# Group 0's input in two transfers by sequence pairs, with the first pair's taps ahead and five zero products before the first wait

### What is the reference?

```python
idx = jnp.arange(248)[:, None] + jnp.arange(8)[None, :]
windows = x[:, idx, :]                                   # 64 x 248 x 8 x 128
W = W_k.reshape(8, 128, 64)
h = jax.nn.relu(jnp.einsum('blfd,fd,fdk->blk', windows, filt, W) + b_k)
h = h + attn(layernorm(h))                               # RWKV recurrence over the tokens
h = h + ffn(layernorm(h))                                # top 2 of 8 experts
```

### What does the change do?

Group 0's `x` is no longer split into even and odd steps of all four sequences, but into the first two sequences (both kinds of steps, 2048 bytes in a row of each partition instead of 512) and the last two. Part 2 of group 0 starts on the first pair alone with two taps; behind a wait for the second transfer, the second pair's taps alternate with the first pair's remaining ones. Five products of a zero tile (256 columns each) stand ahead of the wait for the first weights; they go into unused columns of group 1's banks.

```diff
-            sp.dma_start(Q[0].xT[:, :, 0, :], x[0][:, :, 0, :]).then_inc(x_even, 16)
-            sp.dma_start(Q[0].xT[:, :, 1, :], x[0][:, :, 1, :]).then_inc(x_loaded[0], 16)
+            sp.dma_start(Q[0].xT[:, 0:2], x[0][:, 0:2]).then_inc(x_half, 16)
+            sp.dma_start(Q[0].xT[:, 2:4], x[0][:, 2:4]).then_inc(x_loaded[0], 16)
...
-            def conv(q, part, taps):
+            def conv(q, part, taps, lead=()):
...
-                    pe.wait_ge(*((S[q]["x_summed"], nth(q, "x_summed")) if part == 0 else (x_even, 16) if q == 0 and part == 2 else (x_loaded[q], 16)))
+                    pe.wait_ge(*((S[q]["x_summed"], nth(q, "x_summed")) if part == 0 else (x_half, 16) if 0 in lead else (x_loaded[q], 16)))
...
-                for f in taps:
-                    for a in range(2):
-                        data = (...)[part]
-                        last = mm(...)
+                order = [(f, a) for f in taps for a in range(2)]
+                if lead:
+                    order = [(f, 0) for f in lead] + [p for f in taps for p in ((f, 1), (f + len(lead), 0)) if p[0] < count]
+                for f, a in order:
+                    if lead and (f, a) == (0, 1):
+                        pe.wait_ge(x_loaded[q], 16)
+                    data = (...)[part]
+                    last = mm(...)
...
             pe.wait_ge(zeroed, 1)
+            for k in range(5):
+                keep_warm(1, k % BANKS, FILL)
             pe.wait_ge(first_loaded, 16)
-            conv(0, 2, range(0, 3))
-            conv(0, 2, range(3, 5))
+            conv(0, 2, range(0, 5), range(0, 2))
...
             def sum_x(q):
                 if q == 0:
-                    dve.wait_ge(x_even, 16)
+                    dve.wait_ge(x_half, 16)
                 dve.wait_ge(x_loaded[q], 16)
```

More of the change, by code:

```diff
@@ L142, in audio_tower @@
                                                          "edge_built", "halved", "turned_over", "halves_turned", "late_built", "bases_built", "seated", "stored"))
-        x_even = ctx.enter_context(nc.semaphore("x_even"))
+        x_half = ctx.enter_context(nc.semaphore("x_half"))
         x_loaded = [ctx.enter_context(nc.semaphore(f"x_loaded{q}")) for q in range(QUADS)]
@@ L426, in conv @@
                 at = (0, 0, T)[part]
-                for f in taps:
-                    for a in range(2):
-                        data = (t.x_sum[:, 2 * a:2 * a + 2, :], t.xT[:, 2 * a:2 * a + 2, 1, :], t.xT[:, 2 * a:2 * a + 2, 0, :])[part]
-                        last = mm(bank(q, 2 + (part > 0))[dup[a], at:at + T].rearrange("p (b n) -> p b n", b=2), wconv[:, 7, :] if part == 2 and f == 4 else w[:, f, :],
-                                  data[:, :, f:f + T // 2], start=(f == 0), stop=(f == count - 1), skip_group_check=True)
+                order = [(f, a) for f in taps for a in range(2)]
[4 more added lines that the diff above has]
+                        pe.wait_ge(x_loaded[q], 16)
+                    data = (t.x_sum[:, 2 * a:2 * a + 2, :], t.xT[:, 2 * a:2 * a + 2, 1, :], t.xT[:, 2 * a:2 * a + 2, 0, :])[part]
+                    last = mm(bank(q, 2 + (part > 0))[dup[a], at:at + T].rearrange("p (b n) -> p b n", b=2), wconv[:, 7, :] if part == 2 and f == 4 else w[:, f, :],
+                              data[:, :, f:f + T // 2], start=(f == 0), stop=(f == count - 1), skip_group_check=True)
                 if part != 2 and count - 1 in taps:
```

### What did one profiled run look like?

The page is one execution under the profiler, slowest core; times in us unless marked ns, Lnnn a source line. Parts: engine busy times, 40 slices in busy tenths (PEclk is TensorE's granted clock), DMA queues, the critical chain, the costliest instruction groups (busy, mean ns, idle before and its releaser), DMA issues.

```text
span 137.0 us, 6089 instructions; the slowest of 8 cores (134.3 to 137.0 us)
## 1 busy us (share of the span) xinstructions
PE 118.1 (86%) x2774; PEld 80.8 (59%) x2774; DVE 73.6 (54%) x155; ACT 67.1 (49%) x128; POOL 39.1 (29%) x68
## 2 busy tenths in 40 slices
PE   0099998999998999899898797869899999999980
PEld 0066675353365558688787576743656357795660
DVE  0350124969989887852423565575854853461450
ACT  4100254698965585345434351368357766435600
POOL 8103040525453410000000404003078000798330
PEclk9999999999999999999999999999999999999999
DMA  3770000500022000000000000000000000000004
GB/s 106 177 269 7 0 5 0 170 5 0 0 65 100 2 7 5 0 5 5 5 5 5 5 5 0 5 5 0 5 0 5 0 0 7 5 5 0 5 5 153
DMA packets 2090, 3.94 MB, mean 29 GB/s; under 512 B 144, under 2 KB 1168, under 8 KB 2064
## 3 DMA queue, kind: packets, MB, share of 16 engines
q1 hardware_dynamic: 2064, 3.55, 8.3%
HBM read 3.02 MB, written 0.52 MB: 26 GB/s over the span
## 4 chain that ended last, share of the span: by engine, by line
PE 74%; DVE 9%; ACT 7%; DMA 4%; issue 2%; POOL 1%; SPq 0%; DVEq 0%; ACTq 0%
PE psum L748 11%; PE psum L430 10%; PE psum L735 10%; PE psum L387 8%; PE psum L595 4%; DMA late<-in_x 4%; PE psum L611 3%; PE psum L462 3%; PE psum L558 2%; PE psum L439 2%; PE psum L776 2%; PE psum L762 1%; PE psum L671 1%; PE psum L472 1%; PE psum L658 1%
## 5 line engine op out<-in xcount | busy, mean ns | idle before, releaser
L332 POOL TENSOR_TENSOR st<-st,minus_half 128x8 f32<-128x8 f32 x6 | 10.3, 1712 | 54.6 <-DVE st L1245 54.6
L349 POOL TENSOR_TENSOR kT<-kT,early 128x512 f32<-128x512 f32 x12 | 15.1, 1275 | 18.2 <-DVE early L1425 17.9
L1101 ACT ACTIVATE early<-psum,rest 128x512 f32<-128x512 f32 x24 | 15.3, 690 | 3.8 <-PE psum L735 3.8
L735 PE MATMUL psum<-staged_hats,w_up 64*64 64x512 f32 x128 | 16.8, 605 | 0.1
L1425 DVE TENSOR_TENSOR early<-psum,conv_sum_gate 128x512 f32<-128x512 f32 x14 | 9.7, 690 | 10.9 <-PE psum L748 9.6
L748 PEld LDWEIGHTS psum<-rest,early 128*64 128x64 f32 x384 | 12.1, 138 | 5.7 <-issue 4.0
L748 PE MATMUL psum<-rest,early 128*64 128x64 f32 x384 | 13.3, 224 | 0.2 <-DVE kT L1425 0.2
L430 PE MATMUL psum<-late,w_step 128*64 128x248 f32 x32 | 5.6, 498 | 6.6 <-DMA late<-in_x 6.6
L1339 DVE TENSOR_TENSOR gate_rows<-psum,rest 128x512 f32<-128x512 f32 x10 | 6.9, 690 | 3.6 <-PE psum L595 3.6
L1076 ACT COPY aT_XT<-psum 128x512 f32<-128x512 f32 x8 | 4.7, 587 | 6.8 <-PE psum L387 6.8
L430 PEld LDWEIGHTS psum<-late,w_step 128*64 128x64 f32 x32 | 3.1, 179 | 7.9 <-issue 6.6
(11 more groups left out here) (210 smaller groups left out, 271.0 us busy)
## 6 DMA issues: line engine op xcount, KB each, us to landing
front<-in_front SPq DMA_DIRECT2D x1, 577.5 KB, 8.0
rest<-in_rest SPq DMA_DIRECT2D x1, 568.0 KB, 3.4
late<-in_x SPq DMA_DIRECT2D x2, 256.0 KB, 5.8
late<-in_x SPq DMA_DIRECT2D x1, 512.0 KB, 7.0
w_up<-in_up SPq DMA_DIRECT2D x1, 512.0 KB, 3.5
out<-sq_y SPq DMA_DIRECT2D x2, 256.0 KB, 3.0
first<-in_first SPq DMA_DIRECT2D x1, 268.0 KB, 3.6
```

What stands on the lines that cost most here:

```text
L332: nc.gpsimd.tensor_tensor(Q[q].st[:, 1, :], Q[q].st[:, 0, :], minus_half[:], ALU.pow).then_inc(S[q]["norm_rstd"], 1)
L349: nc.gpsimd.tensor_tensor(t.acc[:], t.acc[:], t.product[:, e % 2, :], ALU.add).then_inc(S[q]["added"], 1)
L735: last = mm(bank(q, k)[dup[b], :], w_up[dup[a], e, b * HALF:(b + 1) * HALF], Q[q].xnT[dup[a], :], start=True, stop=True)
L1101: activation(Q[q].hid[e % HID_SLOTS][a], bank(q, UP_BANKS[n % len(UP_BANKS)]), ACT.Gelu, bias=b_up[:, e:e + 1]).then_inc(S[q]["act_done"], 1)
```

### How long did it take before?

| what | value |
|---|---|
| time, median of 3 | 138.5 us (138.24 to 138.96) |
| span of the profiled execution, slowest core (core 0) | 137.0 us |
| spans of cores 0 to 7 | 137.0, 134.3, 135.8, 134.3, 135.2, 135.7, 134.4, 136.5 us |
| TensorE products, busy | 118.1 us (86%) |
| VectorE / ScalarE / GpSimd busy | 54% / 49% / 29% |
| chain that ended last, by engine | PE 74%, DVE 9%, ACT 7%, DMA 4% |
| in the chain, the wait for `x` (DMA late<-in_x) | 4% |
| TensorE idle until `x` (DMA late<-in_x), once | 6.6 us |
| DMA packets under 2 KB | 1168 of 2090 |
| mean granted TensorE clock, core 0 | 1.000 |

### What was expected?

The prediction took TensorE to set the pace where the change acts, at first at half pace. Full pace sooner (1.7 to 2.1 us) plus earlier x (0.3 to 0.7) gave 2.0 to 2.8, about 2.3: 136.2 us, between 134.9 and 137.9.

### Did it help?

Faster: a run takes 0.55% less time than it did.

The change takes 137.56 us (median of 22 executions, 136.85 to 138.55) against 138.47 us for the kernel before (22 executions): ratio 0.9945, 95% interval 0.9925 to 0.9964. It gains 0.9 us; 2.3 us were forecast. All ratios leave out executions in which a die ran at a granted clock near 0.82 or which took over 1.5% more than the fastest one of their kernel.

The account below looks back on a forecast made before the run.

Parts of the forecast that it names:

- the half pace: TensorE's first products in group 0: 8 to 10 of core 0's 13 slow ones cost 0.21 us less each, 1.7 to 2.1 us.
- What cores 0 and 7 gain, 2.0 to 2.8 us, is the gain of the time, and the spread shrinks: Whole kernel: slowest cores gain 2.0 to 2.8 us, quick starters under 1 us, so the slowest core gains about 2.3 us.
- Zero products bring full pace by 7 to 9 us: TensorE's opening: its first work comes 4 us earlier, so full pace comes by 7 to 9 us, not 12.1, on core 0.
- A zero product takes 0.43 us at half pace, so that five fill 2.7 to 4.9 us: TensorE before part 2's weights are built at 5.4 us: five zero products of about 0.43 us each delay nothing.
- The earlier landing of x is worth 0.3 to 0.7 us on top: Group 0's load: longer DMA rows bring both pieces of x about 0.5 to 1 us earlier, worth 0.3 to 0.7 us.
- The opening reaches the end nearly whole: From group 0's start to the kernel's end: core 1, quicker to start, ends 2.7 us before core 0, 134.3 against 137.0.
- The strongest way to the other side: Group 0's opening: second piece lands at 8.3 us, idle TensorE stays slow, 16 products end at 15.0 not 13.1; 140.4 us.

### Why the forecast had the direction and missed the size

The main cause of the measured gain: five zero products bring TensorE to full pace before the data are there or soon after. Alone, on the kernel before, they give a ratio of 0.9963 (0.9927 to 0.9999), some 0.5 us; VectorE's first add of the sums moves from 13.73 to 12.59 us, mean of the cores. The whole change has 0.9945, and 0.9935 when it was run again.

The main cause why it is 0.9 and not 2.3 us: the forecast took what the two cores with the slowest start would gain for what the time would gain. With the half pace gone another core ends last, one whose second piece of x lands late, and such a core gains next to nothing. When the change was run again under the profiler, the two cores with the latest sum of x (8.84 and 8.21 us) had the two longest spans (138.0 and 135.3 us). On the chip of the experiments (21 executions of the kernel before, nine of the change) the mean core gained 1.3 us (135.3 to 134.0) and the slowest 1.1 (136.5 to 135.4).

Point by point:

- **What cores 0 and 7 gain, 2.0 to 2.8 us, is the gain of the time, and the spread shrinks.** This is the step that failed. Its main term was 1.7 to 2.1 us for the half pace that the zero products remove; they alone shortened the time by 0.5 us. On the cores themselves the term was of the right order: cores 0 and 7 had their first add 6.70 and 7.51 us behind the sum of x before, and 5.86 and 5.64 after. But cores 3 and 5, which before began their products at 5.17 and 5.27 us and were then held by x, had spans of 134.3 and 135.7 us before and 134.7 and 135.8 after. The first add of core 3 came 0.3 us later than before; that of core 5 came 0.8 us earlier, and its stretch behind, with a dip of the clock in it, took 0.9 us more. Even by the forecast's own figures core 5 could not fall by the 1.0 us that 2.3 us on the slowest core ask for, since the cores with a quick start were to gain less than that. The spread did not shrink: on the chip of the experiments the slowest core lay 1.1 us above the mean core before and 1.3 after. Part of the excess of core 0 was chance too: its 137.0 us stand against 136.5 for the slowest core over 28 later executions. How much of the miss that makes is not shown.
- **Zero products bring full pace by 7 to 9 us.** Right, and at the early end: on the core that ended last full pace was there by about 7.5 us. On core 7 it came during the zero products, which took 3.85 us there in place of 4.63.
- **A zero product takes 0.43 us at half pace, so that five fill 2.7 to 4.9 us.** Wrong: on most cores they ran from 1.18 to 5.8 us, 4.63 in all. The forecast had divided the time of 8 tap products by 8 and taken 0.416 us for the length of one; it is the rate of two streams, of which each takes 0.83 us a product at half pace. A zero product spans all 128 columns and has no partner. It starts early because the tile of zeros is ready at 1.1 us. The errors in the length and in the start were luck, as five products thus reach nearly to the data. With four of them the median of all 12 executions was 138.39 us, no better than the kernel before (138.41), and in eight of the 12 the slowest core had the mean clock of 0.987 or 0.988 that marks a fall to half pace. The six quickest give 0.9948.
- **The earlier landing of x is worth 0.3 to 0.7 us on top.** Not shown. The landing came even earlier than the 0.5 to 1 us that were forecast: the sum of x, which starts with the second piece, came at 8.16 us before and 6.76 after, mean of the cores, and over all eight profiled executions 1.2 us earlier with the split than without. But the split by sequence pairs leaves 5.64 us of work behind the landing where the split by even and odd steps leaves 4.45, so that it gives back what it brings: the mean first add is at 12.59 us with the zero products alone, and at 12.43 and 12.94 in two executions of the change. The second pair's 13 products, 0.418 us each, all start when its piece is there, and before, they started on the even steps. The first pair's taps do not set the end: with four of its products left out altogether the ratio was 0.9936 beside 0.9935 for the whole change. Without the zero products the split makes the kernel slower (1.0045, 1.0017 to 1.0074). With them, 0.9945 and 0.9935 beside 0.9963 would be 0.25 to 0.4 us for it, but the intervals overlap.
- **The opening reaches the end nearly whole.** Nearly. From first add to the end it took 121.7 us before and 122.0 after, mean of the cores. The 0.3 us lie on cores 4 to 7 (121.7 to 122.2), whose granted clock stood at 0.81 from about 14 to 17 us. When the change was run again the dip was absent and the ratio 0.9935 (0.9908 to 0.9962), which does not differ from 0.9945; the dip is not needed to explain the miss, and its worth in the time stays open.
- **The strongest way to the other side** (TensorE idle until the second piece, and staying slow, 140.4 us) was a real mechanism. With the taps ahead taken out, three of eight cores did just this: 2.3 to 2.4 us idle, granted clock down to 0.51 to 0.67 between 9 and 12 us, first add at 14.8 to 15.2 us, and three executions took 138.49, 138.75 and 140.33 us. In the change the taps ahead mostly prevent it: the slowest core had the mark of it in none of 22 executions, and in two of 11 when it ran again.

Products in different column halves proceed side by side: 8 tap products of the two pairs take 1.67 us, while one pair alone needs 0.418 us for each of its own. The Trainium skill, TensorEngine Tiling (Array Packing), section Key Properties, says of tiles that they "operate independently". The trace agrees.

### What carries over to other kernels?

Forecast the time from the core that will end last after the change, not from the one that ends last before it: list the gain core by core and take the new maximum. Before dividing a load in two, count for either division the work that can be done on the first piece alone and the work that must follow the second; landing 1.2 us earlier is worth next to nothing if 1.2 us more must follow. Where an engine runs two streams side by side, take the duration of one product from one stream, and find which stream ends last; bringing the other forward buys no time. Products of zeros ahead of the first data can pay, if the first real products would run at half pace and if no long idle gap follows them: size them to reach the data, not just to reach full pace. Five were better than four here; six were not tried. Take the base of a forecast from the spread of all cores and runs, as the slowest core of one execution is partly chance, and look at the executions that a ratio leaves out: the kernel itself can be their cause.

### What did the runs show of the hardware?

- TensorE's full pace can be lost in short gaps. After five zero products (3.9 to 4.3 us of work) an idle time of 2.33 to 2.36 us before the data brought the granted clock to 0.50 on three cores, while another kept 1.00 after 1.85 us (4.6 us of work before it); a core of the change itself fell to 0.50 after waiting 1.91 us.
- Before its first change the granted clock reads 1.00 whatever the pace is: in the kernel before it is 1.00 on core 0 from the start, while the first 8 tap products take 3.33 us and 8 later ones 1.67 us. The records' durations (0.62 against 0.37 us for the same form) tell, not the clock column.
- With rows of 2048 bytes instead of 512 a 256 KB transfer took 4.3 us instead of 5.2 from issue to landing, mean over the cores of the change and of the kernel before. The order of the data changed with the rows, so that the length of the rows alone is not shown to be the cause.
- In the first series the granted clock of cores 4 to 7 fell together. Core 5 of the change, stretches:

```profile
12.00:13.00 1.00, 1.00 (x13) 0.74 (x11) 0.00 (x0) 0.01 (x1) 0.38 (x1) 1.00 0.00 0
14.00:17.00 3.00, 3.00 (x60) 2.07 (x57) 0.05 (x1) 1.30 (x3) 0.00 (x0) 0.81 0.02 5
18.00:19.00 1.00, 1.00 (x14) 0.68 (x12) 0.00 (x0) 1.00 (x5) 1.00 (x1) 1.00 0.00 0
```
